# A mixture-of-experts layer at the end of a vision tower: experts in pairs, gates moved to the input of w3, down-projection by features

**Trace summary.** The page is one execution under the profiler, slowest core; times in us unless marked ns, Lnnn a source line. Parts: engine busy times, 40 slices in busy tenths (PEclk is TensorE's granted clock), DMA queues, the critical chain, the costliest instruction groups (busy, mean ns, idle before and its releaser), DMA issues.

```text
span 330.7 us, 4322 instructions
## 1 busy us (share of the span) xinstructions
PE 300.8 (91%) x1579; PEld 184.5 (56%) x1579; DVE 144.6 (44%) x412; ACT 104.0 (31%) x216; POOL 38.6 (12%) x85
## 2 busy tenths in 40 slices
PE   5598998998989999979979999999899997999984
PEld 2473564766754786656554444454556475546544
DVE  3214446585044235471491111140815684348552
ACT  1335543334426552532651111111440102143220
POOL 8002601000022001000000000000421200323200
PEclk9699999999995999999999999999999997999996
DMA  7932199992000000000000000000000000000000
GB/s 161 180 82 66 43 211 154 159 155 33 2 0 0 2 1 2 0 0 2 0 0 0 0 2 0 0 0 3 2 0 2 0 0 0 2 0 0 0 0 17
DMA packets 31872, 10.58 MB, mean 32 GB/s; under 512 B 30420, under 2 KB 31531, under 8 KB 31854
## 3 DMA queue, kind: packets, MB, share of 16 engines
q1 hardware_dynamic: 31694, 9.53, 19.1%
q10 hardware_dynamic: 160, 0.82, 1.1%
HBM read 10.21 MB, written 0.13 MB: 31 GB/s over the span
## 4 chain that ended last, share of the span: by engine, by line
PE 67%; DVE 12%; issue 11%; ACT 4%; DMA 3%; POOL 2%; DVEq 0%; SPq 0%; POOLq 0%; ACTq 0%
PE bank L1507 17%; PE bank L1615 5%; PE bank L1160 5%; PE bank L1378 4%; DMA region_a<-in_x_dram 3%; PE bank L1388 3%; PE bank L1200 2%; PE bank L1342 2%; PE bank L1306 2%; POOL rs L403 2%; PE bank L1604 2%; PE bank L1498 2%; PE bank L1601 2%; PE bank L1349 1%; PE bank L1567 1%
## 5 line engine op out<-in xcount | busy, mean ns | idle before, releaser
L1160 PE MATMUL bank<-other_b,ident_b 128*128 128x512 bf16 x262 | 64.8, 392 | 4.5 <-POOL other_b L383 3.3
L1507 PE MATMUL bank<-w2s,region_b 128*128 128x512 f32 (+1 forms) x120 | 54.0, 592 | 0.0
L454 ACT ACTIVATE region_b<-bank 128x512 f32<-128x512 f32 (+4 forms) x45 | 25.1, 567 | 83.7 <-PE bank L1498 48.8
L1160 PEld LDWEIGHTS bank<-other_b,ident_b 128*128 128x128 bf16 x262 | 25.3, 101 | 34.8 <-issue 6.2
L1507 PEld LDWEIGHTS bank<-w2s,region_b 128*128 128x128 f32 x120 | 21.6, 190 | 21.5 <-issue 21.5
L403 POOL TENSOR_TENSOR rs<-var,half_neg 128x4 f32<-128x4 f32 x12 | 12.1, 1011 | 167.6 <-DVE var L695 127.7
L1007 DVE TENSOR_TENSOR region_b<-x,upath 128x512 f32<-128x512 f32 x17 | 11.7, 692 | 38.7 <-PE bank L1498 38.3
L454 ACT ACTIVATE region_a<-bank 128x512 f32<-128x512 f32 (+2 forms) x29 | 17.3, 595 | 27.1 <-PE bank L1615 11.8
L1615 PE MATMUL bank<-xt,padded 128*128 128x512 f32 (+1 forms) x48 | 21.5, 597 | 0.0
L460 ACT ACTIVATE xc<-h,mv 128x64 f32<-128x64 f32 x32 | 8.5, 344 | 26.9 <-DVE var L695 26.9
L454 ACT ACTIVATE att_t<-bank 128x512 f32<-128x512 f32 x16 | 9.4, 597 | 15.9 <-PE bank L1456 6.0
(11 more groups left out here) (294 smaller groups left out, 452.6 us busy)
## 6 DMA issues: line engine op xcount, KB each, us to landing
w2s<-in_L_ffn_w2s_dram SPq DMA_DIRECT2D x2, 2032.0 KB, 23.4
region_a<-in_x_dram SPq DMA_DIRECT2D x4, 448.0 KB, 10.6
f_w<-in_L_ffn_W_dram SPq DMA_DIRECT2D x4, 256.0 KB, 5.1
region_c<-in_L_tok_weight_dram ACTq DMA_DIRECT2D x2, 400.0 KB, 6.1
w_nat<-in_L_ffn_w_dram SPq DMA_DIRECT2D x2, 320.0 KB, 3.8
w2e_nat<-in_L_ffn_w_dram SPq DMA_DIRECT2D x1, 340.0 KB, 5.1
padded<-in_L_attn_Wq_dram SPq DMA_DIRECT2D x1, 128.0 KB
padded<-in_L_attn_Wk_dram SPq DMA_DIRECT2D x1, 128.0 KB
```

The costliest lines, as they stand in the source:

```text
L454: return act.activation(dst, src, func, **kw).then_inc(sem(done), 1)
L1160: pe.matmul(bank[b][:, :], ident_b[:, :], bc(other_b[:, :], 1, 4), start=True, stop=True)
L1507: last = pe.matmul(bank[4 + q][:, :], z_t[:, s, tok(q)], weights, start=first, stop=final, skip_group_check=True)
```

**Starting point.**

| | us |
|---|---|
| median of 3 runs | 331.2 |
| lowest, highest | 329.37, 331.71 |
| profiled execution, its own time | 332.37 |
| its span in the profile | 330.7 |
| TensorE busy / VectorE / ScalarE / GpSimd | 300.8 / 144.6 / 104.0 / 38.6 |

**Reference program.**

```python
flat = _rmsnorm(x, ln2_w).reshape(-1, Cx)
probs = softmax(flat @ router_w.T)
tp, ti = top_k(probs, 2)
tp = tp / (sum(tp) + 1e-09)
weights = sum(tp[..., None] * one_hot(ti, NE), axis=1)
out = 0
for e in range(NE):
    hh = silu(flat @ w1[e].T) * (flat @ w3[e].T)
    out = out + weights[:, e:e + 1] * (hh @ w2[e].T)
return x + out
```

**Patch.** The eight experts are taken as four pairs. w1 and w3 are transposed so that one expert of a pair lies on partitions 0 to 63 and the other on 64 to 127, and the normalized input is held twice, on both halves. Silu of w1's products is computed for all pairs first and kept in SBUF; the gates multiply the normalized tokens (GpSimd, token-major), which are transposed and scaled again as w3's input. The down-projection gives features by tokens, even experts on rows 0 to 63 of bank 6 and odd ones on rows 64 to 127, summed in PSUM over all pairs; a last matmul with two stacked identities adds the halves and returns to token-major. The result leaves in two DMAs. The e3_slot tile and its copies are gone. Ahead of the layer, w13's transposes are 8 wide and 8 short ones instead of 22, and the matmuls without use behind them are 16 instead of 11.

```diff
@@ -135,8 +135,12 @@
         pathw, onehot, right, esim, silu = views(region_a, (Q, 256), (Q, 256), (Q, 256), (Q, T), (4, T))
         ht_odd, x4_twice, inner_twice = views(region_a, (4, T), (T,), (Q, 2 * D))
         picked = esim
+        silu3, x9_twice, twice9 = views(region_a, (3 * NE // 2, T), (T,), (Q, 2 * D))
+        xg, gx, main3, tail3 = views(region_b, (2, T), (2, Q * 2 * D), (NE, T), (NE // 2, T))
+        main3 = main3[:, 0:4, :].rearrange("p (i s) t -> p i s t", s=2)
+        gx = gx.rearrange("p b (q s d) -> p b q s d", q=Q, s=2)
+        sum3 = region_c[:, 0:T]
         out_t = silu
-        silu = silu.rearrange("p (s c) t -> p s c t", s=2)
         qt0 = region_b[0:D, 12 * T:13 * T]
         tok_half = region_b[0:D, 13 * T:14 * T]
         att0 = region_b[:, 13 * T:14 * T].rearrange("p (q n) -> p q n", q=Q)
...
@@ -188,9 +192,11 @@
         b2s = sb("b2s", [P, 2, D])
         w2s = sb("w2s", [P, PARENTS, D])
         w2low = sb("w2low", [P, 8 + 2, D])
-        NB13 = -(-NE * HID3 // P)
-        w13_nat = sb("w13_nat", [P, 2, NB13, D])
-        w13_t = sb("w13_t", [D, 2, NB13 * P])
+        w13_nat = sb("w13_nat", [P, 2, NE, D])
+        w13_end = sb("w13_end", [TAIL, 2, NE, D])
+        w13_m = sb("w13_m", [P, 2, NE // 2, P])
+        w13_e = sb("w13_e", [P, 2, NE // 2, P])
+        two_i = sb("two_i", [P, D])
         w2e_nat = sb("w2e_nat", [P, NE // 2, HID3])
 
         w2e_t = sb("w2e_t", [P, 2, NE * D])
...
@@ -350,9 +355,10 @@
                     load("w2s_in", dst[:, :, r, :], a["L2_ffn_w2s"][2 ** lv - 1:2 ** (lv + 1) - 1].rearrange(
                         "n d o -> d n o"))
 
-            sp.wait_ge(sem("f3_acc"), NE // 2 + 1)
-            sp.dma_start(out.rearrange("(q g) n d -> (g n) q d", q=Q), yacc[:, :, :]).then_inc(sem("out_done"), 16)
-            sp.wait_ge(sem("out_done"), 16)
+            sp.wait_ge(sem("f3_out"), 1)
+            sp.dma_start(out.rearrange("(q g) n d -> (g n) q d", q=Q)[:, 0:2, :], yacc[:, 0:2, :])\
+              .then_inc(sem("out_done"), 16)
+            sp.wait_ge(sem("out_done"), 32)
 
         @block.gpsimd
         def _(pool):
...
@@ -433,19 +440,12 @@
                 root(name, row)
 
 
-            pool.wait_ge(sem("w13_t_ready"), 6)
-
-            def fill_slot(i, s):
-                e = i * 2 + s
-                if not first_round(i):
-                    pool.wait_ge(sem("f3_up"), e * 3 - 3)
-                for j in range(2):
-                    pool.tensor_copy(e3_slot[0:D, s, j * P:(j + 1) * P], w13_t[:, j, ds(e * HID3, P)])\
-                        .then_inc(sem(f"e3_slot_in{s}"), 1)
-                    pool.tensor_copy(e3_slot[0:D, s, 2 * P + j * D:2 * P + j * D + TAIL],
-                                     w13_t[:, j, ds(e * HID3 + P, TAIL)]).then_inc(sem(f"e3_slot_in{s}"), 1)
-
-            over_experts(pool, fill_slot)
+            pool.wait_ge(sem("r3_gates"), 1)
+            for i in range(NE // 2):
+                if i >= 2:
+                    pool.wait_ge(sem("xg_tr"), i - 1)
+                pool.tensor_tensor(gx[:, i % 2, :, :, :], twice9[:, :, :].rearrange("p q (s d) -> p q s d", s=2),
+                                   bc(gates[:, 1, :, 2 * i:2 * i + 2], 3, D), ALU.mult).then_inc(sem("gx_ready"), 1)
 
         @block.scalar
         def _(act):
...
@@ -637,10 +637,13 @@
             evac(z_t[:, 0, :], bank[0][:, :], "z_tr", CHUNKS, "z_t_ready")
 
 
-            for n in range(6):
-                j, g = n // 3, n % 3
-                cols = min(512, NE * HID3 - 512 * g)
-                evac(w13_t[:, j, g * 512:g * 512 + cols], bank[n % 2][0:D, 0:cols], "w13_tr", n + 1, "w13_t_ready")
+            act.wait_ge(*nth("ft_zeroed"))
+            for j in range(2):
+                evac(w13_m[:, j, :, :].rearrange("p i h -> p (i h)"), bank[j][:, :], "w13_tr", j + 1, "w13_t_ready")
+            for odd in range(2):
+                rows = slice(odd * D, (odd + 1) * D)
+                evac(w13_e[rows, :, :, odd * D:odd * D + TAIL].rearrange("p j i h -> p (j i) h"),
+                     bank[0][rows, 0:NE * TAIL].rearrange("p (j h) -> p j h", h=TAIL), "w13_tr", 3, "w13_t_ready")
 
 
             centre(hs[6], "f7")
...
@@ -656,14 +659,30 @@
             evac(small[:, 0, 0:Q * NE].rearrange("p (q e) -> p q e", q=Q),
                  small[:, 1, 0:Q * NE].rearrange("p (q e) -> p q e", q=Q), "r3_shifted", 1, "r3_exp", ACT.Exp)
 
-            def silu3(i, s):
-                e = i * 2 + s
-                if not first_round(i):
-                    act.wait_ge(sem("f3_ht"), e * 2 - 2)
-                evac(silu[:, s, 0, :], bank[3 * s][:, :], "f3_up", e * 3 + 1, "f3_silu", ACT.Silu)
-                evac(silu[0:TAIL, s, 1, :], bank[3 * s + 2][0:TAIL, :], "f3_up", e * 3 + 3, "f3_silu", ACT.Silu)
-
-            over_experts(act, silu3)
+            def silu_pair(i):
+                for c in range(3):
+                    m = P if c < 2 else D + TAIL
+                    evac(silu3[0:m, 3 * i + c, :], bank[3 * (i % 2) + c][0:m, :], "f3_up", 3 * i + c + 1, "f3_silu",
+                         ACT.Silu)
+
+            def gated_pair(i):
+                if i >= 2:
+                    act.wait_ge(sem("f3_up"), 3 * (NE // 2) + 3 * (i - 1))
+                evac(xg[:, i % 2, :], bank[7][:, :], "xg_tr", i + 1, "xg_ready", ACT.Identity,
+                     scale=cols128[:, COL_LN + 3:COL_LN + 4])
+
+            for i in range(3):
+                silu_pair(i)
+            gated_pair(0)
+            silu_pair(3)
+            for i in range(1, NE // 2):
+                gated_pair(i)
+            for half in range(2):
+                evac(sum3[:, half * 256:(half + 1) * 256], bank[6][:, half * 256:(half + 1) * 256], "f3_down", NE // 2,
+                     "f3_summed")
+            act.wait_ge(sem("f3_out"), 2)
+            act.dma_start(out.rearrange("(q g) n d -> (g n) q d", q=Q)[:, 2:Q, :], yacc[:, 2:Q, :])\
+               .then_inc(sem("out_done"), 16)
 
         @block.vector
         def _(dve):
...
@@ -1097,49 +1118,38 @@
             attention4("a3", causal_bias[:, :], None)
             dve.wait_ge(sem("a3_down"), 1)
             link(dve.tensor_tensor(yacc[:, :, :], xs[7][:, :, :], tiles(7), ALU.add))
-            scaled_by_rms(yacc[:, :, :], inner[:, :, :], 1.0 / D, 1e-6, 0.0, "x9", "x9n_ready")
-            dve.tensor_tensor(yacc[:, :, :], yacc[:, :, :], hs[7][:, :, :], ALU.add).then_inc(sem("f3_acc"), 1)
+            mean_square(yacc[:, :, :], "x9", 1.0 / D, 1e-6, 0.0)
+            rsqrt(0, "x9")
+            dve.tensor_tensor(twice9[:, :, :].rearrange("p q (s d) -> p q s d", s=2), bc(yacc[:, :, :], 2, 2),
+                              bc(bc(rs[:, 0, :], 2, 2), 3, D), ALU.mult).then_inc(sem("x9n_ready"), Q)
+            dve.wait_ge(*tile_of("x9n_ready"))
+            link(dve.tensor_tensor(yacc[:, :, :], yacc[:, :, :], hs[7][:, :, :], ALU.add))
             dve.wait_ge(*nth("x9n_tr"))
-            dve.tensor_scalar(xt[9][0:D, :], bank[2][0:D, :], cols128[0:D, COL_LN + 3:COL_LN + 4], None, ALU.mult)\
+            dve.tensor_scalar(x9_twice[:, :], bank[2][:, :], cols128[:, COL_LN + 3:COL_LN + 4], None, ALU.mult)\
                 .then_inc(sem("x9nt_ready"), 1)
 
-            def hidden3(i, s):
-
-                e = i * 2 + s
-                if not first_round(i):
-                    dve.wait_ge(sem("f3_down"), i)
-                dve.wait_ge(sem("f3_up"), e * 3 + 2)
-                dve.wait_ge(sem("f3_silu"), e * 2 + 1)
-                dve.tensor_tensor(ht[:, s, 0, :], silu[:, s, 0, :], bank[3 * s + 1][:, :], ALU.mult)\
-                    .then_inc(sem("f3_ht"), 1)
-                dve.wait_ge(sem("f3_silu"), e * 2 + 2)
-                dve.tensor_tensor(ht[s * D:s * D + TAIL, 0, 1, :], silu[0:TAIL, s, 1, :],
-                                  bank[3 * s + 2][D:D + TAIL, :], ALU.mult).then_inc(sem("f3_ht"), 1)
-
-            def combine3(i):
-
-                pair = ytmp[:, :, :, :].rearrange("p s q d -> p (s q d)").rearrange("p (q s d) -> p q s d", q=Q, s=2)
-                dve.wait_ge(sem("f3_down"), i + 1)
-                dve.tensor_tensor(pair, bank[6][:, :].rearrange("p (q s d) -> p q s d", q=Q, s=2),
-                                  bc(gates[:, 1, :, ds(i * 2, 2)], 3, D), ALU.mult).then_inc(sem("f3_gated"), 1)
-                dve.wait_ge(sem("f3_gated"), i + 1)
-                dve.wait_ge(sem("f3_acc"), i + 1)
-                dve.tensor_tensor(yacc[:, :, :], yacc[:, :, :], pair[:, :, 0, :], ALU.add)\
-                    .then_inc(sem("f3_half"), 1)
-                dve.wait_ge(sem("f3_half"), i + 1)
-                dve.tensor_tensor(yacc[:, :, :], yacc[:, :, :], pair[:, :, 1, :], ALU.add)\
-                    .then_inc(sem("f3_acc"), 1)
+            def products(i):
+
+                base = 3 * (i % 2)
+                for c in range(3):
+                    m = P if c < 2 else D + TAIL
+                    if i >= 2 and c == 0:
+                        dve.wait_ge(sem("f3_down"), i - 1)
```

(161 more changed lines are left out.)

**Effect.** The kernel now needs 2.5% less time.

| | before | after |
|---|---|---|
| median, us | 330.44 (4 runs) | 322.33 (4 runs) |
| lowest, highest | 329.37, 331.71 | 320.86, 323.85 |
| profiled execution, its own time | 332.37 | 321.47 |
| its span | 330.7 | 318.7 |
| TensorE busy in the span | 300.8 | 290.6 |

The ratio is 0.9754, 95% interval 0.9712 to 0.9796: 2.5% faster. The ratios of the experiments are to the kernel before run beside them, 329.78 us in the median of 13 executions.

What follows compares the result with a forecast made beforehand. TensorE was taken to bound the last stage: 31.4 us of matmuls become 23 to 28 us, with ScalarE work added and gates earlier. VectorE ends near 318 or 323 us; 322 us expected, between the two, range 318 to 327.5.

Steps and rivals of the forecast that it cites:

- TensorE bounds the layer, 31.4 us of it: Last stage, router's logits to the end: TensorE bounds it; four expert pairs at 7.84 us make 31.4 us before the change.
- 16 slots of 0.87 us, 13.9 us for the up-projection: Up-projection: 16 of 24 matmuls run two and two on 64 rows, leaving 16 slots, 13.9 us instead of 20.9.
- The column halves overlap or not: 5.2 or 10.4 us: Down-projection, 12 matmuls of 64 output rows: 5.2 us instead of 10.5 if column halves overlap, 10.4 if not.
- New transposes and a closing set, about 4 us: Last stage: four new sets of four transposes and a closing set of matmuls add roughly 4 us.
- ScalarE adds to it with Silus and scalings: Last stage: twelve Silus and four scalings at about 0.62 us, from 293.58 on; the first ten end near 299.8.
- short exchanges: Last stage, after the first gated input: two or three short exchanges with ScalarE, within work ending near 317; no separate size.
- Gates 6 us earlier: Last stage: gates no longer wait for hidden products; ready near 296.2 instead of 302.3, first gated input near 300.
- The w13 transposes save half a microsecond: The earlier transposes of w13 save about half a microsecond.
- The clock falls for the whole layer, 338 us: Handovers idle TensorE, its clock falls: 24 us of matmuls become about 42, kernel about 338 us; slower given 0.03.
- VectorE's last sum: End of last stage, before output DMA: VectorE ends near 318 with overlapping columns, 323 without, instead of 328.25.

**Why the prediction was right, and which step missed.**

The forecast was 322 us with a range of 318 to 327.5; the measured median is 322.33 us, against 330.44 us before. The main cause of the outcome is that TensorE now runs two half-size matmuls at once. With the two column halves of the down-projection put on the same columns the layer lost 5.11 us and the kernel took 327.12 us. With the two row halves of the up-projection put on the same rows the layer lost 6.81 us and the kernel took 327.21 and 327.7 us. With both edits the kernel took 332.86 to 335.42 us in three executions, 1.4% more than before the change (ratio 1.0136, interval 1.0059 to 1.0212). So the overlap is worth 11.92 us in the layer, where 8.57 us were won in all: by this estimate the rest of the change costs about 3.3 us more than it gives. It does give something. The 2.04 us in which TensorE waited for VectorE ahead of the last down-projection are gone, and so are 0.87 us of matmuls at a granted clock of 0.50 behind that wait. What these handovers are worth was not tried by itself.

- *TensorE bounds the layer, 31.4 us of it.* Right in the main: in the chain of the kernel after, nearly all is TensorE too. 24 up-projection matmuls still stand there, and their time fell from 20.9 us (24 x 0.87) to 8 x 2.10 = 16.8 us. The wait of 2.04 us for VectorE in the layer before was not counted.
- *16 slots of 0.87 us, 13.9 us for the up-projection*: a couple of half-row matmuls, and the tails, would take 0.87 us each. This step missed by 2.9 us. A couple takes 1.06 and the tails 1.04 us, because each stands behind a group of another shape (only the first couple, 1.07 us, does not, and this leaves it unexplained). Where equal shapes followed each other, the second took 0.86 us. The row I had read, eight records in 2.16 us in an earlier layer of the kernel before, has no such change within it, so it could not show this price. Of its surplus, taken as 0.4 us of fill, about 0.17 us is the clock, by an estimate from the trace: 0.50 was granted for its first 0.35 us. The 1.99 us that are left are what a couple behind a wait took in this change, 1.13 us, and 0.86 us for an equal one behind it. The Trainium skill's page "TensorEngine Tiling (Array Packing)", section "Tiling Modes", says that changing the tiling mode drains TensorE while changing the tile does not. The runs agree and put 0.14 to 0.20 us on one such change here. A group of 106 rows or columns behaved as a full one: 106x64 took 0.86 us behind 128x64, and 128x106 took 0.86 us behind 128x128.
- *The column halves overlap or not: 5.2 or 10.4 us.* Left open between the two. They overlap: 1.01 + 1.01 + 0.86 + 1.87 + 0.89 = 5.64 us. The same section of the Trainium skill's page lists 128x64 as two tiles that work independently; the loss of 0.85 us in every couple on shared columns agrees.
- *New transposes and a closing set, about 4 us.* Measured 0.44 + 0.44 + 0.60 + 0.60 + 1.09 = 3.17 us.
- *ScalarE adds to it with Silus and scalings.* Not in the first half: in the chain from the first couple to 303.5 us there is TensorE alone. ScalarE's nine Silus there took 4.80 us, 0.53 each and not 0.62. TensorE waited for ScalarE only for two copies of the gated input, 0.84 us each, and for 0.58 us ahead of the closing matmuls. Issuing the transposes ahead of the down-projection took the two waits of 0.84 us away, and the layer became 2.11 us shorter. Those two are the "short exchanges" that were forecast.
- *Gates 6 us earlier.* Right. They were ready 11.8 us after the router's first matmul and are ready 5.8 us after it.
- *The w13 transposes save half a microsecond.* 0.77 us: ahead of the next level's transposes the chain had run through TensorE's transposes, ScalarE's copies and eleven matmuls without use, and now runs through VectorE's statistics. Read from the two traces, not tried by itself.
- *The clock falls for the whole layer, 338 us.* Did not happen: the granted clock is 1.00 from 290 to 318 us. With neither kind of half overlapped, 12 us at 0.50 stood in the profiled execution, which took 342.7 us.

That the number came out so close is luck. The forecast had VectorE's last sum end at 318 us with overlapping columns and at 323 us without, where it had ended at 328.25 us. These ends are 10.3 and 5.3 us earlier, and taken off the median of 331.2 us they give about 321 and 326 us; the prediction does not give this step, and 322 us stands 1 us above the lower one, for the case that the columns do not overlap. They did overlap, so the lower one should have been met. But the layer took 29.2 us where 27.5 us (318 less 290.5) stood for it, mainly for the changes of shape that were not counted. The 1 us kept for the columns covered most of that.

**What to carry to other kernels.**

Two matmuls on different halves of TensorE's rows or of its columns cost what one costs; here they stood next to each other, and no run put them apart. Count how often neighbouring groups change their shape, and give each change its price from a row that has such a change in it. Look up the granted clock of a row before taking a price from it. When the work on the bounding engine shrinks, the next wait is a handover; here moving four transposes in front of a down-projection was worth as much as a quarter of the whole gain in the layer (2.11 of 8.57 us, in one run).

**What the runs showed of the hardware.**

- Two float32 matmuls of 512 columns of moving data on different column halves took 0.86 us together behind a group of their own shape, and 1.72 us on the same half. On different row halves they took 0.86 us behind their own shape; behind another shape they took 1.06 us, and 1.91 us on the same half.
- A group behind one of another shape took 0.14 to 0.20 us longer than behind one of its own: 64x128 behind 128x106 and back, 64x64 behind 64x128, 128x64 behind 128x106, and 128x128 behind 128x64 (four transposes 0.60 us, against 0.44 behind 128x106). Nothing was paid for 106x64 behind 128x64 or for 128x106 behind 128x128. One couple does not fit: the first of the layer took 1.07 us behind the router's matmuls, which are 64x128 too but of only 8 columns of moving data. Why was not tried.
- TensorE, busy in every tenth of a microsecond from 295 to 307 us, was granted 0.50 of its clock in one execution of the kernel without overlap, and 1.00 in the same stretch of the change itself. What decides this was not tried.
